# A macaron stack with a gated recurrence on one Trainium2 core: the calls of all engines in another order

### What does this kernel compute?

```
x = L0_attn_x                                  # (2, 1024, 128)
x = x + 0.5 * ffn(layernorm(x))                # "L0_ffn": 6 layers, see below
x = x + recurrence(layernorm(x))               # "L0_attn": 1024 steps, one after another
x = x + 0.5 * ffn(layernorm(x))                # the same 6 layers once more
x = x + 0.5 * experts(x); x = x + attention(x); x = x + 0.5 * experts(x)

def ffn(x):                                    # per layer, 16 heads of 64, window 32
    x = local_attention(rotary(l2norm(q)), rotary(l2norm(k)), v) @ Wo + x   # q, k, v = shift_tokens(x) @ Wqkv
    x = (a * gelu(gate)) @ W2 + b2 + x         # a, gate = layernorm(shift_tokens(x)) @ W1 + b1

def step(carry, inp):                          # of the recurrence
    i_t, f_t, o_t = sigmoid(x_i + h @ Wih), sigmoid(x_f + h @ Wfh), sigmoid(x_o + h @ Woh)
    g_t = tanh(x_g + h @ Wgh)
    c_t = f_t * c + i_t * g_t
    n_t = f_t * n + i_t * exp(g_t @ Weg + beg)
    h_t = o_t * (c_t / n_t)
```

### What was edited?

The four lists of calls are put in another order. On TensorE, `values` and `attend` of a tile no longer stand two to a slot at the first of the two places (slots 4 to 6) and stand together at another (slot 13), the two halves of `project_k(i - 2)` come into one slot, one transpose of probabilities goes between the halves of `project_q(i - 1)`, and single transposes change slots; between the pieces the array goes once more an iteration to 32 columns and back. On VectorE, `largest`, `centre`, `normalise` and `residual` change slots, and the statistics of the recurrence's output are drawn together in one slot (and those behind them in the next ones). ScalarE and GpSimd follow. No call is added or left out: the arithmetic is the same.

```diff
@@ -385,7 +385,7 @@
 def added_at(t):
 
     last = (t + 1) * P - 1 + FIRST_SLOT
-    return FIRST_ITERATION + last // STEPS_AN_ITERATION + (last % STEPS_AN_ITERATION >= 3)
+    return FIRST_ITERATION + last // STEPS_AN_ITERATION + (last % STEPS_AN_ITERATION >= 5)
 
 
 def prepared_at(t):
@@ -812,32 +812,32 @@
         turn_probs(i - 5, 1)
         attend(i - 5, 0)
         step()
+        turn_q(i - 3, 0)
         values(i - 4, 0)
-        turn_q(i - 3, 0)
-        step()
+        step()
+        turn_q(i - 3, 1)
         attend(i - 5, 1)
+        step()
         values(i - 4, 1)
         turn_output(i - 5)
         step()
-        turn_q(i - 3, 1)
+        project(f - 1)
         project_k(i - 2, 0)
-        step()
         make_weights(f - 1, 0)
-        project(f - 1)
         project_k(i - 2, 1)
         step()
         values(i - 4, 2)
+        turn_k(i - 3, 0)
+        step()
         rows(f - 3)
-        step()
-        turn_k(i - 3, 0)
         turn_k(i - 3, 1)
         values(i - 4, 3)
         step()
+        score(i - 3, 0)
         y_rows(f - 1)
-        score(i - 3, 0)
+        step()
+        project_q(i - 1, 0)
         turn_probs(i - 4, 0)
-        step()
-        project_q(i - 1, 0)
         project_q(i - 1, 1)
         step()
         attend(i - 4, 0)
@@ -846,32 +846,32 @@
         score(i - 3, 1)
         step()
         values(i - 3, 0)
-        step()
         attend(i - 4, 1)
+        step()
         values(i - 3, 1)
-        step()
-        y_back(f - 1)
+        turn_output(i - 4)
+        step()
         project_k(i - 1, 0)
         project_k(i - 1, 1)
-        turn_output(i - 4)
+        y_back(f - 1)
         b_rows(f - 1)
         step()
         values(i - 3, 2)
         turn_q(i - 2, 0)
-        step()
         back(f - 3)
+        step()
         values(i - 3, 3)
         turn_k(i - 2, 0)
-        step()
         make_weights(f - 1, 1)
+        step()
+        b_back(f - 1)
         turn_q(i - 2, 1)
-        b_back(f - 1)
         gates(f - 3)
         step()
+        turn_k(i - 2, 1)
         project_q(i, 0)
         score(i - 2, 0)
         project_q(i, 1)
-        turn_k(i - 2, 1)
         step()
         lins(f - 3)
         step()
@@ -1202,39 +1202,39 @@
         rotate_k(i - 2, 1)
         statistics(f - 3)
         step()
-        y_statistics(f - 1)
         squares_k(i - 2)
         step()
         norms(i - 2, 0)
         norms(i - 2, 1)
+        step()
+        rotate_q(i - 1, 0)
+        step()
+        largest(i - 3)
+        step()
+        rotate_q(i - 1, 1)
+        centre(i - 3, 0)
+        step()
+        y_statistics(f - 1)
         y_root(f - 1, 0)
-        step()
-        rotate_q(i - 1, 0)
-        step()
-        rotate_q(i - 1, 1)
-        step()
+        centre(i - 3, 1)
         y_root(f - 1, 1)
-        largest(i - 3)
-        step()
-        centre(i - 3, 0)
+        residual(i - 4)
         y_normalise(f - 1)
-        centre(i - 3, 1)
+        step()
+        squares_q(i - 1)
         normalise(f - 3)
         step()
-        squares_q(i - 1)
         b_statistics(f - 1)
-        step()
-        residual(i - 4)
+        b_root(f - 1, 0)
         rotate_k(i - 1, 0)
-        step()
-        b_root(f - 1, 0)
         b_root(f - 1, 1)
+        step()
         b_normalise(f - 1)
         rotate_k(i - 1, 1)
         step()
+        squares_k(i - 1)
         row_sums(i - 3)
         invert(i - 3)
-        squares_k(i - 1)
         step()
         norms(i - 1, 0)
         norms(i - 1, 1)
@@ -1500,33 +1500,33 @@
         take_probs(i - 5, 1)
         step_g()
         step()
+        exponent(i - 4)
+        step_g()
+        step()
         take_values(i - 4, 0)
         step_g()
+        take_output(i - 5)
+        step()
         take_q(i - 3, 0)
-        step()
-        take_output(i - 5)
-        exponent(i - 4)
-        step_g()
-        step()
         take_values(i - 4, 1)
         step_g()
+        step()
+        evacuate(f - 1)
         take_q(i - 3, 1)
-        step()
-        evacuate(f - 1)
+        keep_made(f - 1, 0)
         step_g()
-        keep_made(f - 1, 0)
         step()
         square_k(i - 2)
+        take_values(i - 4, 2)
         step_g()
         step()
-        take_values(i - 4, 2)
         take_k(i - 3, 0)
         take_rows(f - 3)
+        take_values(i - 4, 3)
         step_g()
-        take_values(i - 4, 3)
-        step()
+        step()
+        take_k(i - 3, 1)
         take_y_rows(f - 1)
-        take_k(i - 3, 1)
         step_g()
         step()
         take_probs(i - 4, 0)
@@ -1539,16 +1539,16 @@
         step_g()
         step()
         take_values(i - 3, 0)
+        take_output(i - 4)
         step_g()
         step()
-        take_output(i - 4)
         take_values(i - 3, 1)
         step_g()
         step()
         take_y_back(f - 1)
         exponent(i - 3)
+        step_g()
         take_b_rows(f - 1)
-        step_g()
         step()
         square_k(i - 1)
         take_values(i - 3, 2)
@@ -1556,12 +1556,12 @@
         step()
         take_q(i - 2, 0)
         scale(f - 3)
+        take_values(i - 3, 3)
         step_g()
-        take_values(i - 3, 3)
-        step()
+        keep_made(f - 1, 1)
+        step()
+        take_b_back(f - 1)
         take_k(i - 2, 0)
-        keep_made(f - 1, 1)
-        take_b_back(f - 1)
         take_q(i - 2, 1)
         step_g()
         step()
@@ -1718,24 +1718,24 @@
     pool.wait_ge(s.zeroed, 2)
     for f in range(LAST):
         i = 2 * f
+        move_k(i - 2)
+        add_q(i - 2)
+        norm_k(i - 3)
         add_h(f)
-        norm_q(i - 3)
-        norm_k(i - 3)
-        add_q(i - 2)
         shift_rows(f - 3)
+        shift(i - 1)
         norm_probs(i - 4, 0)
-        move_k(i - 2)
+        shift(i)
         norm_probs(i - 4, 1)
         add_k(i - 2)
         norm_q(i - 2)
+        add_y(f - 1)
+        norm_k(i - 2)
         add_q(i - 1)
-        norm_k(i - 2)
-        add_y(f - 1)
-        shift(i)
+        move_k(i - 1)
+        norm_probs(i - 3, 0)
+        norm_q(i - 1)
         add_k(i - 1)
-        shift(i + 1)
-        norm_probs(i - 3, 0)
-        move_k(i - 1)
         norm_probs(i - 3, 1)
```

More of the change, by code:

```diff
@@ L835, in tensor_program @@
         step()
+        score(i - 3, 0)
         y_rows(f - 1)
-        score(i - 3, 0)
-        turn_probs(i - 4, 0)
         step()
         project_q(i - 1, 0)
+        turn_probs(i - 4, 0)
         project_q(i - 1, 1)
@@ L848, in tensor_program @@
         values(i - 3, 0)
+        attend(i - 4, 1)
         step()
-        attend(i - 4, 1)
         values(i - 3, 1)
+        turn_output(i - 4)
         step()
-        y_back(f - 1)
         project_k(i - 1, 0)
         project_k(i - 1, 1)
-        turn_output(i - 4)
+        y_back(f - 1)
         b_rows(f - 1)
@@ L860, in tensor_program @@
         turn_q(i - 2, 0)
+        back(f - 3)
         step()
-        back(f - 3)
         values(i - 3, 3)
         turn_k(i - 2, 0)
+        make_weights(f - 1, 1)
         step()
-        make_weights(f - 1, 1)
+        b_back(f - 1)
         turn_q(i - 2, 1)
-        b_back(f - 1)
         gates(f - 3)
         step()
+        turn_k(i - 2, 1)
         project_q(i, 0)
@@ L1209, in vector_program @@
         norms(i - 2, 1)
-        y_root(f - 1, 0)
         step()
@@ L1213, in vector_program @@
         step()
-        rotate_q(i - 1, 1)
-        step()
-        y_root(f - 1, 1)
         largest(i - 3)
         step()
+        rotate_q(i - 1, 1)
         centre(i - 3, 0)
+        step()
+        y_statistics(f - 1)
+        y_root(f - 1, 0)
+        centre(i - 3, 1)
+        y_root(f - 1, 1)
+        residual(i - 4)
         y_normalise(f - 1)
-        centre(i - 3, 1)
+        step()
+        squares_q(i - 1)
         normalise(f - 3)
         step()
-        squares_q(i - 1)
         b_statistics(f - 1)
+        b_root(f - 1, 0)
+        rotate_k(i - 1, 0)
+        b_root(f - 1, 1)
         step()
-        residual(i - 4)
-        rotate_k(i - 1, 0)
-        step()
-        b_root(f - 1, 0)
-        b_root(f - 1, 1)
         b_normalise(f - 1)
@@ L1502, in scalar_program @@
         step()
-        take_values(i - 4, 0)
-        step_g()
-        take_q(i - 3, 0)
-        step()
-        take_output(i - 5)
         exponent(i - 4)
@@ L1510, in scalar_program @@
         step()
+        take_values(i - 4, 0)
+        step_g()
+        take_output(i - 5)
+        step()
+        take_q(i - 3, 0)
         take_values(i - 4, 1)
         step_g()
-        take_q(i - 3, 1)
         step()
         evacuate(f - 1)
+        take_q(i - 3, 1)
+        keep_made(f - 1, 0)
         step_g()
-        keep_made(f - 1, 0)
         step()
         square_k(i - 2)
+        take_values(i - 4, 2)
         step_g()
         step()
-        take_values(i - 4, 2)
         take_k(i - 3, 0)
         take_rows(f - 3)
+        take_values(i - 4, 3)
         step_g()
-        take_values(i - 4, 3)
         step()
+        take_k(i - 3, 1)
         take_y_rows(f - 1)
```

(1 more changed line is left out.)

### Where does the old version spend its time?

One profiled execution on the slowest core, in us unless ns is written; L12 is line 12 of the kernel. 1 busy time (PEld: TensorE's weight loads), 2 busy tenths in 40 slices (PEclk: granted clock), 3 DMA queues, 4 the chain that ended last, 5 costly groups with the idle time before them and its releaser, 6 DMA issues. The chain is left out here.

```text
span 5451.1 us, 144161 instructions
## 1 busy us (share of the span) xinstructions
PE 5048.1 (93%) x52660; PEld 3376.6 (62%) x52660; DVE 4476.2 (82%) x14704; ACT 2986.2 (55%) x7179; POOL 2374.7 (44%) x2224
## 2 busy tenths in 40 slices
PE   4999999999999999999999999999998999996878
PEld 2555555677777777766677777777665555554453
DVE  4888888888888888888888888888888888885737
ACT  2666666555555555555555555555555667674020
POOL 3666666443433434333343434334335666662000
PEclk6999999999999999999999999999999999998888
DMA  3111001100000000000000000000000001100000
GB/s 121 34 38 34 22 27 43 33 17 19 14 18 17 15 18 15 27 6 21 6 27 14 18 18 18 17 15 27 5 23 28 30 19 31 31 8 11 2 0 18
DMA packets 106588, 123.36 MB, mean 23 GB/s; under 512 B 55014, under 2 KB 87480, under 8 KB 98872
## 3 DMA queue, kind: packets, MB, share of 16 engines
q1 hardware_dynamic: 105788, 114.34, 6.8%
q10 hardware_dynamic: 124, 0.03, 0.0%
HBM read 91.28 MB, written 23.07 MB: 21 GB/s over the span
## 5 line engine op out<-in xcount | busy, mean ns | idle before, releaser
L1633 POOL TENSOR_TENSOR t<-t 128x1024 f32<-128x1024 f32 x192 | 454.1, 2365 | 992.5 <-DVE t L951 992.5
L1640 POOL TENSOR_TENSOR t<-t 128x1024 f32<-128x1024 f32 x192 | 453.5, 2362 | 932.3 <-DVE t L951 932.3
L599 PE MATMUL banks<-Wvo,xq 128*32 128x512 f32 x6144 | 819.7, 605 | 4.1 <-ACT Vw L1343 2.1
L524 PE MATMUL banks<-h,lent 128*128 128x64 f32 (+12 forms) x6144 | 812.0, 265 | 0.0
L524 PEld LDWEIGHTS banks<-h,lent 128*128 128x128 f32 x6144 | 778.7, 194 | 1.4
L1343 ACT COPY Vw<-banks 128x512 f32<-128x512 f32 x768 | 450.2, 586 | 326.5 <-PE banks L599 321.1
L520 PEld LDWEIGHTS banks<-h,lent 128*128 128x128 f32 x2048 | 320.0, 192 | 459.7 <-DVE h L932 432.9
L1266 ACT ACTIVATE ge<-banks 128x2 f32<-128x2 f32 x1024 | 176.2, 172 | 728.9 <-PE banks L520 719.9
L1648 POOL TENSOR_TENSOR t<-t,rnorm 128x1024 f32<-128x1024 f32 x192 | 365.5, 1903 | 436.4 <-DVE rnorm L94 434.2
L946 DVE TENSOR_TENSOR t<-banks,rl 128x1024 f32<-128x1024 f32 x384 | 468.2, 1219 | 86.4 <-ACT sq L1298 45.3
L520 PE MATMUL banks<-h,lent 128*128 128x64 f32 (+7 forms) x2048 | 408.4, 281 | 114.8 <-DVE h L932 109.2
(11 more groups left out here) (339 smaller groups left out, 10389.3 us busy)
## 6 DMA issues: line engine op xcount, KB each, us to landing
Wqk<-in_L_ffn_Wqkv SPq DMA_DIRECT2D x24, 1024.0 KB, 5.0
Wvo<-wvo_kept SPq DMA_DIRECT2D x18, 1024.0 KB, 5.0
rl<-tables SPq DMA_DIRECT2D x24, 512.0 KB, 3.8
W<-in_L_ffn_W SPq DMA_DIRECT2D x24, 341.0 KB
tables<-tables SPq DMA_DIRECT2D x6, 1024.0 KB
wvo_kept<-Wvo SPq DMA_DIRECT2D x6, 1024.0 KB, 6.0
v_kept<-Vw SPq DMA_DIRECT2D x24, 256.0 KB, 2.3
Vw<-v_kept SPq DMA_DIRECT2D x24, 256.0 KB, 2.7
```

Source lines behind the costliest of these rows:

```text
L524: last = pe.matmul(ending(sb, to, 6, wide, gate), c.Wg[:, gate + 1, 1, :], h.to_broadcast([P, wide, B]), start=False, stop=True, skip_grou ...
L599: last = pe.matmul(vp[WIN * hq:WIN * hq + WIN, :], c.xq[n % 4][:, WIN * w:WIN * w + WIN], c.Wvo[stage % 2][:, hq, :], start=True, stop=True)
L1633: pool.tensor_tensor(t1, t1, t2[:, :], ALU.add).then_inc(s.q_sum, 1)
L1640: pool.tensor_tensor(t1, t1, t2[:, :], ALU.add).then_inc(s.k_sum, 1)
```

### How long did it take before?

| | |
|---|---|
| time, median of 3 runs | 5455.93 us (5454.06 to 5466.67) |
| the profiled execution | 5453.02 us, its span 5451.1 us |
| TensorE (PE) busy | 5048.1 us, 93% |
| VectorE (DVE) busy | 4476.2 us, 82% |
| ScalarE (ACT) busy | 2986.2 us, 55% |
| GpSimd (POOL) busy | 2374.7 us, 44% |
| one iteration with the recurrence in it, from the start of a slot 1 to the next (PE L520, timeline) | 2699.27 to 2761.07 us |
| PE busy in two stretches of 1000 us | 960.73 us (200:1200, nearly without recurrence), 960.90 us (1500:2500, with it) |

### What did the forecast say?

TensorE was taken to set the pace nearly everywhere, idle only where a slot's piece is shorter than a step's chain. 35 us less for waits, 13 us more for trips gave about 5434 us, range 5395 to 5474.

### What happened to the run time?

The kernel needs nearly the same time, 0.34% less.

The changed kernel takes 5440.77 us (median of 7 runs, 5431.95 to 5445.65) against 5456.03 us in the same runs: ratio 0.9966, 95% interval 0.9956 to 0.9976, that is 18.5 us (0.34%) faster by the ratio; the two medians alone lie 15.3 us apart. Its profiled execution has a span of 5443.7 us, 7.4 us less than that of before.

What follows compares the result with a forecast made beforehand.

Steps and rivals of the forecast that it cites:

- Waits removed inside the recurrence: Iterations with the recurrence: TensorE's waits for h of 0.44, 0.46 and 0.41 us go, 1.31 us an iteration.
- new short slots: Iterations with the recurrence: three slots made short on TensorE wait about 0.20 us each, giving 0.60 us back.
- the mechanism named: TensorE's regrouped pieces cut its waits for h, net 0.71 us in each of 49 iterations, 35 us less.
- The transpose beside the long norms: Slot 10: a transpose of probabilities beside VectorE's long norms should take up the 0.46 us wait.
- One more trip to 32 columns: TensorE, all 101 iterations: 0.06 to 0.2 us a trip, 6 to 20 us in all, say 13 us more.
- The eight iterations that take back the recurrence's output: Norms freed of a root gain; statistics in slot 14 and b_rows right behind y_back lose; taken as even.
- Both mechanisms named: Eight output iterations: norms freed of a root behind them (gain), b_rows put right behind y_back (loss); no separate sizes.

### Why was the prediction right?

The prediction said 5434 us, 22 us faster; measured were 5440.77 us, 18.5 us faster by the ratio. The main cause is the one named: with another division of the pieces among the slots, TensorE waits less for h, which a step hands to the next, at the start of a step. It waits 0.78 us in place of 1.81 us in an iteration with the recurrence (61.80 to 60.77 us), and 43.5 us in place of 109.2 us over the kernel. Most of that was paid back: TensorE's busy time rose by some 42 us, 28.5 us of them in the iterations without the recurrence. Point by point:

- **Waits removed inside the recurrence, and new short slots.** Said: three waits of 0.44, 0.46 and 0.41 us go, three slots made short wait 0.20 us each, 0.71 us an iteration and 35 us in all. Measured: the three went, the new short slots wait 0.15, 0.27 and 0.15 us (0.57 us in place of 0.60), and 41 plain iterations (with the recurrence, without its output) lost 35.5 us, 0.87 us each. But a fifth wait of 0.30 us went too, which the rows read ahead did not list. It hangs on GpSimd's order, which the prediction left out: before, the first instruction of VectorE's norms took 0.84 us, for it ended only with a multiply of the probabilities on GpSimd; after it takes 0.20 us. With the probabilities alone scaled ahead of norm_q on GpSimd, that instruction took 0.94 us, the slot waited 0.44 us again, the iteration took 61.21 us and the 41 iterations 19.0 us more. So 16.5 us are left for the mechanism named, 0.40 us an iteration, where 0.71 us less 0.06 to 0.2 us for a trip was said.
- **The transpose beside the long norms.** Said: in slot 10 it takes up the 0.46 us. With the transpose alone put back, the 0.46 us did return, but the 0.27 us wait of the slot it came from went, and the iteration grew by 0.05 us only. This part of the bundle earns almost nothing in a plain iteration; the 12 us that the kernel lost lay for the most part in the eight iterations that take the output back.
- **One more trip to 32 columns.** Said: 0.06 to 0.2 us a trip, 13 us in all, in every iteration. Measured without the recurrence: 0.30 us, undersized since only the way in was read from a row, and 16.6 us in all, by the run that took that one trip out again (5424.20 us). With the recurrence TensorE also goes to 32 columns once more, 15 times in place of 14, and no run took that trip out. TensorE's busy time rose by 0.20 us an iteration there; how much of it is the trip is not shown.
- **Iterations without the recurrence.** Here a step was missing: the prediction saw nothing in them but the trip. They lost 30.3 us. TensorE's idle time in them hardly changed (79.0 to 80.8 us): three waits of before, 1.3 us an iteration together, went, and three others came. Its busy time rose by 28.5 us, of which half is the trip (14.5 us less without it); the rest is spread over many pieces and was not taken apart. With the one trip taken out they took 15.5 us less, with GpSimd's probabilities scaled ahead of norm_q 20.1 us less; each alone, and together more than the loss, which can be, as the change also took the three earlier waits out (the pair alone was not run). GpSimd's last call now waits behind the last norms of VectorE, and TensorE 0.67 us for it behind the recurrence. The new wait for VectorE's rotation (0.52 us) is no cause of its own: with the rotation ahead TensorE waited 0.75 us for the normalised rows, and the iteration grew from 36.99 to 37.18 us. The third, for a copy of ScalarE (0.23 us), was taken out only together with others.
- **The eight iterations that take back the recurrence's output.** Said: even. They won 13.3 us. Both mechanisms named were there: the step behind the norms waited 3.26 us and no longer does, and b_rows right behind y_back waits 1.43 us for GpSimd. They did not cancel. Behind the norms, an instruction of the root took 1.77 us in each of the eight iterations before and ended with a multiply of GpSimd; after, it takes 0.17 us in all of them. With the statistics alone put back on VectorE it took 1.77 us in all eight again, the eight took 43.7 us more and the kernel 5483.60 us.

So the total was right partly by luck. The loss outside, 30.3 us, was set some 17 us too low (13 us, for all 101 iterations), and the gain of 13 us in the eight was not seen. GpSimd's order was left out as well: as far as the one run shows it won 19.0 us inside and cost 20.1 us outside, about nothing in the end (5442.46 us with it put back).

### What carries over to other kernels?

Where an in-order list on one engine is threaded with a serial chain, count for each slot the piece against the chain: the gain of another order comes out of the waits at the chain's first instruction, and a piece that is moved out makes a new wait where it came from. Then count the same order in the stretches where the chain does not run; they pay for each change of array width (0.30 us there and back) and for every input that the other engines now bring later. Look at the engines that are far from busy too: here GpSimd, 44% busy, set one wait of the chain through an instruction of VectorE that it held. A wait in such a loop is not always a cause by itself: of those taken out here one paid (GpSimd's probabilities, 20.1 us outside the recurrence), the others moved to the next input. Mixing the lists of two orders gained nothing (5460.32 us, ratio 0.9998) or lost much (5662.27 us).

### What did the runs show of the hardware that was not expected?

The granted clock fell during a wait of TensorE of some 3 us here and stayed at the lower level for a while behind it, so that the wait cost more than its length. (With the shorter waits for h in the 41 plain iterations it did not fall: it is 1.00 over them in both kernels.) Busy time by stretch of the kernel before (length, then each engine; PEclk is the granted clock): TensorE works in the first stretch, waits for h in the second and works again in the third.

```profile
2510.00:2520.00 10.00, 9.99 (x124) 7.15 (x121) 9.08 (x47) 6.53 (x19) 2.77 (x2) 1.00 0.00 1
2520.30:2523.40 3.10, 0.00 (x0) 0.00 (x0) 2.79 (x12) 0.00 (x0) 1.20 (x1) 0.81 0.02 5
2523.50:2527.00 3.50, 3.47 (x30) 3.12 (x34) 2.34 (x10) 1.00 (x4) 0.00 (x0) 0.50 0.00 0
```

The granted clock of 0.50 is 1.2 of 2.4 GHz, and the six products of a step (PE L524) took 1.39 us there, 0.78 us elsewhere. The changed kernel has the shorter wait of 1.43 us at that place (behind one of 0.72 us), but stayed at the lower level longer; in the kernel before the mean from 2527 to 2531 us is 0.75 already, and 1.00 from 2531 us on:

```profile
2522.00:2525.50 3.50, 2.78 (x14) 1.48 (x13) 3.12 (x17) 0.79 (x4) 0.00 (x0) 1.00 0.00 0
2525.50:2528.50 3.00, 1.57 (x11) 1.34 (x12) 2.83 (x10) 1.94 (x4) 1.94 (x2) 0.92 0.03 8
2528.50:2532.00 3.50, 3.50 (x17) 1.67 (x16) 3.50 (x5) 1.86 (x4) 3.44 (x4) 0.50 0.00 0
...
2536.00:2541.00 5.00, 5.00 (x25) 3.39 (x18) 4.21 (x20) 2.26 (x7) 0.00 (x0) 0.50 0.42 154
```

That iteration took 75.16 us after and 74.84 us before, though TensorE stood idle in it for 3.4 us in place of 8.6.

A small instruction of VectorE can be held by one of GpSimd. In the kernel before, the second instruction of the root of four numbers took 1.77 us in each of the eight iterations, against 0.17 us in the changed kernel, and ended 0.02 us after GpSimd's multiply (timeline; start, duration):

```profile
2519.60 1.90 POOL L1648 TENSOR_TENSOR t<-t,rnorm 128x1024 f32<-128x1024 f32 x1 [5.25 <-DVE rnorm L94]
...
2519.75 1.77 DVE L85 TENSOR_SCALAR gr<-gv 128x4 int32<-128x4 int32 x1
```

The Trainium skill, "SBUF — State Buffer", section "SBUF: two separate sides", has VectorE, for some of its instructions, and GpSimd share a port pair as an exclusive lock, held for a whole instruction; these two rows agree (they end at 2521.50 and 2521.52 us), and so do those of the norms above (0.94 us in place of 0.20).
